# Gated cross-attention and top-2 FFN: another place for the gating and for the copy of the turned gates

## The diff under test

Two lists of steps are put in another order; no operation is added, removed or altered. On VectorE all seven pieces of the gating move behind other steps: slot 1 now starts with the maximum and the first two pieces of the post-processing, and the gating's first piece follows `low_x`. `finish` now stands after three pieces of the gating, where it stood after all seven, and the last four pieces come among the rest of the post-processing. Slots other than slot 1 have no gating and keep their order on VectorE. On ScalarE, in slot 1, the first exponential of the next sequence and the copy of the turned gates now stand ahead of `evacuate_turned`; the other slots keep their order. The waits are those of the operations and move with them.

```diff
--- before.py
+++ after.py
@@ -842,12 +842,14 @@
                         squared(sf, e[2])
                     if j == 2 and third:
                         evacuate_xT(third[0])
-                    if near[-1]:
-                        evacuate_turned(*near[-1])
-                    if near[1]:
+                    if j == 1 and near[1]:
                         exponent(*near[1], 0)
                     if j == 1 and spread(i - 1):
                         gate_rows(i - 1)
+                    if near[-1]:
+                        evacuate_turned(*near[-1])
+                    if j != 1 and near[1]:
+                        exponent(*near[1], 0)
 
             steps(step)
 
@@ -1160,26 +1162,21 @@
                         weighed(sf, pf, pending)
                     if near[-2]:
                         routed(*near[-2])
-                    take(gating)
                     take(top_scores)
                     take(post)
-                    take(gating)
                     take(top_scores)
-                    take(gating)
                     take(post)
-                    take(gating)
                     take(top_scores)
                     if near[-2]:
                         low_x(*near[-2])
                     take(gating)
                     take(gating)
-                    take(gating)
-                    if j == 1 and exists(i - 2) and not last(i - 2):
-                        finish(sf, pf)
                     take(top_scores)
                     if e[0] is not None:
                         gated_or_weighed(sf, pf, e[0])
                     take(gating)
+                    if j == 1 and exists(i - 2) and not last(i - 2):
+                        finish(sf, pf)
                     take(post)
                     take(top_scores)
                     take(post)
```

## The computation

```python
# attention, 16 heads of 8, over LayerNorm(LayerNorm(x)) and LayerNorm(ctx)
x = x + tanh(g_xattn) * attention(layernorm(x), ctx)
# FFN with 8 experts, of which each position takes its best 2
xf = layernorm(x)
logits = xf @ w_router
top_vals, top_idx = top_k(logits, 2)
probs = softmax(top_vals)
h = square(relu(einsum('nc,ecd->ned', xf, w1)))
y_all = einsum('ned,edc->nec', h, w2)
out = x + tanh(g_ffn) * sum(y_all[top_idx] * probs)
```

## The kernel as it stood

| What | Before |
|---|---|
| median of 3 runs | 401.38 us (397.15 to 403.08) |
| profiled execution, its time | 394.16 us |
| its span | 392.3 us |
| PE busy | 335.7 us (86%) |
| DVE busy | 236.9 us (60%) |
| ACT busy | 178.9 us (46%) |
| POOL busy | 105.5 us (27%) |
| granted TensorE clock, mean | 0.87 |

### Profiler output for the unedited kernel

One profiled execution on the slowest core, in us unless ns is written; L12 is line 12 of the kernel. 1 busy time (PEld: TensorE's weight loads), 2 busy tenths in 40 slices (PEclk: granted clock), 3 DMA queues, 4 the chain that ended last, 5 costly groups with the idle time before them and its releaser, 6 DMA issues.

```text
span 392.3 us, 8185 instructions
## 1 busy us (share of the span) xinstructions
PE 335.7 (86%) x2799; PEld 253.9 (65%) x2799; DVE 236.9 (60%) x935; ACT 178.9 (46%) x408; POOL 105.5 (27%) x188
## 2 busy tenths in 40 slices
PE   0869898789999789976999689979997998989693
PEld 0435565566787577855687477857785786677573
DVE  4693857665677456865477456866666566314553
ACT  1333445543745245543555246545654455334352
POOL 6473251434031603161031603150312001200000
PEclk9996989956999669976999869979998899558998
DMA  4411310363355431926055531815191500340000
GB/s 99 141 24 54 90 44 2 70 92 139 124 92 71 149 135 41 121 70 217 4 93 68 162 123 40 124 30 219 37 123 32 217 3 4 92 154 2 1 28 27
DMA packets 18456, 32.95 MB, mean 84 GB/s; under 512 B 4905, under 2 KB 11530, under 8 KB 18416
## 3 DMA queue, kind: packets, MB, share of 16 engines
q1 hardware_dynamic: 14270, 24.45, 24.9%
q0 software_dynamic: 3296, 7.93, 8.5%
q10 hardware_dynamic: 850, 0.05, 0.1%
HBM read 21.04 MB, written 2.21 MB: 59 GB/s over the span
## 4 chain that ended last, share of the span: by engine, by line
PE 36%; DVE 8%; DMA 6%; issue 3%; ACT 2%; POOL 1%; DVEq 0%; POOLq 0%
PE y L585 10%; PE c L532 5%; DMA gb<-gates_scratch 4%; PE s L510 3%; PE h L576 3%; PE ab L488 2%; PE h L577 2%; PE h L578 2%; DMA gates_scratch<-gatesT 2%; PE ab L549 2%; PE ab L556 1%; PE c L543 1%; PE ab L438 1%; DVE y_out L1073 1%; DVE negm L939 1%
## 5 line engine op out<-in xcount | busy, mean ns | idle before, releaser
L939 DVE TENSOR_REDUCE negm<-ab 128x4 f32<-128x308 f32 x128 | 59.5, 476 | 56.0 <-PE ab L488 55.0
L775 ACT ACTIVATE p<-s 77x512 f32<-77x512 f32 x128 | 74.9, 586 | 24.8 <-PE s L510 23.9
L510 PEld LDWEIGHTS s<-qs,ks 104*77 104x77 f32 x512 | 60.8, 168 | 11.0 <-issue 4.9
L585 PE MATMUL y<-w2s,hs 128*128 128x128 f32 x448 | 65.2, 292 | 1.3 <-ACT hs L782 1.3
L510 PE MATMUL s<-qs,ks 104*77 104x128 f32 x512 | 64.3, 254 | 0.1
L585 PEld LDWEIGHTS y<-w2s,hs 128*128 128x128 f32 x448 | 59.8, 207 | 1.8 <-ACT hs L782 1.7
L488 PE MATMUL ab<-ks,qs 96*128 96x312 f32 x128 | 55.0, 431 | 5.0 <-DVE negm L939 2.4
L532 PE MATMUL c<-p,vs 77*32 77x128 f32 x1024 | 54.5, 307 | 0.1
L782 ACT ACTIVATE hs<-u 128x512 f32<-128x512 f32 x56 | 35.1, 628 | 37.1 <-DVE u L1060 35.7
L1227 POOL TENSOR_SCALAR rs<-mv 128x1 f32<-128x1 f32 x32 | 8.0, 250 | 157.8 <-DVE mv L980 157.7
L1060 DVE SCALAR_TENSOR_TENSOR u<-h,gb 128x512 f32<-128x512 f32 x56 | 38.0, 681 | 17.9 <-DMA gb<-gates_scratch 16.0
(11 more groups left out here) (130 smaller groups left out, 525.8 us busy)
## 6 DMA issues: line engine op xcount, KB each, us to landing
gb<-gates_scratch SPq DMA_DIRECT2D x14, 768.0 KB, 5.7
gb<-gates_scratch SPq DMA_DIRECT2D x7, 512.0 KB, 3.8
qs<-q_hi SPq DMA_DIRECT2D x12, 256.0 KB, 5.5
ks<-k_hi SPq DMA_DIRECT2D x60, 39.0 KB
x_res<-in_x_dram POOLq DMA_DIRECT2D x8, 256.0 KB, 7.1
out_dram<-y_out POOLq DMA_DIRECT2D x8, 256.0 KB, 2.8
x_sb<-in_x_dram POOLq DMA_DIRECT2D x6, 256.0 KB, 3.7
qs<-q_lo SPq DMA_DIRECT2D x6, 256.0 KB, 7.7
```

Of the source, the lines that this page charges most:

```text
L510: mm = nc.tensor.matmul(p[0:N, T * i:T * i + T], ks[:, par, c, i, NP * j:NP * j + N], qs[:, par, c, T * j:T * j + T], start=True, stop=True)
L585: mm = nc.tensor.matmul(bank_y[:, D * b:D * b + D], hs[:, e % 2, T * b:T * b + T], w2s[:, e, :], start=(e == 0 and b == 0), stop=(e == E - ...
L775: nc.scalar.activation(p32[:, c, :], src, ACT.Exp).then_inc(p_done, 1)
L939: nc.vector.tensor_reduce(negm[:, :, c], bank_ab[bank][:, 0:J * NP].rearrange("t (i n) -> t i n", n=NP)[:, :, 0:N], AX.X, ALU.max, negate= ...
```

## Measured

The kernel now needs 6.5% less time.

| What | Before | After |
|---|---|---|
| median | 399.26 us of 4 runs (396.55 to 403.08) | 375.93 us of 4 runs (370.32 to 383.19) |
| ratio | | 0.935, 95% interval 0.930 to 0.941 |
| profiled execution, its time | 394.16 us | 371.10 us |
| its span | 392.3 us | 369.3 us |
| VectorE's wait for `gb` | 16.0 us | 4.2 us |

The kernel is 6.5% faster. The medians here hold every run and the ratios leave out the slower ones, as 380.75 and 383.19 us of after, at a lower granted clock.

The account below looks back on a forecast made before the run. It took VectorE as nearly the only limit in the changed slot, with the gates' transfers binding about four rounds of seven. Its sum was 401.4 - 7.6 (earlier copy) - 2 (VectorE) + 1 (clock) = 393 us, range 385 to 401.

Parts of the forecast that it names:

- How many rounds are bound by the gates: Gates' two transfers, 4% and 2% of the chain, some 24 us at 6.7 us a round: about four rounds of seven.
- What one bound round gives: ScalarE's copy of the gates in slot 1 at about 216.5 us, not 218.46: 1.9 us, four times, 7.6 us.
- a loss of 1 us from a TensorE that idles less: TensorE's clock: about 1 us taken off the gain, as less idling may be granted a lower clock.
- The shorter stretch on VectorE: VectorE's critical stretch in slot 1: perhaps 0.3 us shorter in each of seven rounds, 2 us more gain.
- The order of events: Slot 1: gates near 215.9 us, still before xn at 216.44; TensorE turns them at once, ScalarE copies at about 216.5.
- The rival: GpSimd's stores and loads lengthen gates' transfers, ScalarE's delay holds up scores: about 402 us; chance of within 2%, 0.46.

## Afterwards

### Why the prediction was right in direction and too small in size

A round of the kernel has four slots. In slot 1 VectorE makes a group's gates, which go through memory and are first used in slot 2 (the first gated operation), in seven rounds.

The main cause: ScalarE no longer copies the turned gates behind the evacuation of the turned activations, and so they set out on their way through memory 2.1 to 3.1 us earlier against the slot that needs them (rounds 2 to 4). VectorE's waits for the gates fell from 16.0 to 4.2 us. ScalarE's new order alone gave a ratio of 0.942, where the whole change gave 0.935; with its exponential moved and the copy left behind, it was 0.9985. The copy moved without the exponential was not run.

- **How many rounds are bound by the gates: four in seven, from the transfers' 4% and 2% of the chain.** The number came out, by luck. The chain of before reaches back only to 169.7 us, so it covers rounds 3 to 7, and the transfers are on it in rounds 3, 4, 5 and 7. In rounds 3, 5 and 7 (start us, us, what):

```profile
174.27 2.90 DMA gates_scratch<-gatesT
177.19 4.48 DMA gb<-gates_scratch
...
262.65 1.39 DMA gates_scratch<-gatesT
264.05 3.30 DMA gb<-gates_scratch
...
338.54 1.38 DMA gates_scratch<-gatesT
339.94 4.24 DMA gb<-gates_scratch
```

The rounds that gave the time were 2, 3, 4 and 7, with waits of 3.17, 3.55, 3.41 and 2.94 us: their slot 2 gives 17.6 of the 23.0 us by which the span shrank. Round 5 is on the chain, but its wait was 0.87 us and it gave 0.7; round 2 lies ahead of what the chain covers and gave 4.5. A transfer's time on the chain isn't what moving it can save; the wait at its end is nearer to that.
- **What one bound round gives, 1.9 us.** This is the step that failed; it was 4.5, 4.7, 5.7 and 2.8 us. The term was too small for two reasons.
- *The first: how early the copy comes.* 1.9 us was the advance of ScalarE's copy in one round, with the end of the slot left where it was. Against the start of slot 2 the copy moved from 1.26, 1.50 and 0.95 us ahead of it (rounds 2 to 4) to 3.39, 3.90 and 4.04 us, that is by 2.1, 2.4 and 3.1 us. The stretch from slot 2's start to the first gated operation shrank by 2.2, 2.6 and 3.5 us, nearly the same. The advance was 0.2 to 1.2 us more than the sum had.
- *The second, and the larger: what the wait did to TensorE's clock.* In rounds 2 to 4 the rest of slot 2, in which nothing waits for a gate, shrank too, by 2.3, 2.1 and 2.2 us. Before, TensorE had stood idle for 3.38 and 3.06 us in rounds 3 and 4, and late in that time its granted clock fell to the lower of its two levels (1.2 GHz) and stayed there for most of the rest: mean 0.64 to 0.66, and eight products took 2.02 us, after the change 1.10. (In round 2 TensorE was idle for 1.73 us, the clock was at half from the start of the slot on, and its mean behind the wait was 0.66 too.) That the idle time sets this was tested on the kernel before: with TensorE given other products during the wait, and the wait itself left at 3 to 3.7 us, the clock was 1.00 behind it in all three rounds, and the stretch was 1.1 to 2.5 us shorter; the whole kernel, though, took 0.994 of its time (0.987 to 1.002), as two later rounds became 3.6 us longer. The Trainium skill states a rule that agrees: TensorE's clock is gated down to 1.2 GHz when the array idles and is let up to 2.4 GHz by activity ("TensorE: Matmul & The Clock Gate", Part 1, The HAM clock gate). The prediction counted the clock the other way, a loss of 1 us from a TensorE that idles less; the mean clock rose from 0.87 to 0.897. How much of this part a usual execution gains isn't shown: half clock in slot 2 comes without a wait for the gates too. With ScalarE's new order alone, slot 2 of round 5 had no such wait and still took 12.4 us, at 0.70 behind its first gated operation.
- **The shorter stretch on VectorE, 2 us over seven rounds.** Near, and unproven in size. Slot 1 of six rounds lost 3.3 us in all, and 1.6 us with VectorE's order alone, which measured a ratio of 0.985, whose interval (0.971 to 1.000) holds both nothing and more than this.
- **The order of events.** Right: the gates, now made later, were expected 0.5 us ahead of xn, the second LayerNorm's output, and came 0.96 us ahead, and the copy no longer waits for xn.
- **The rival, that GpSimd's transfers take the advance away and ScalarE's delay holds up the scores.** Neither does, but both are there. ScalarE now waits 0.5 us for the turned gates in five rounds, 1.1 and 1.3 us in the two others, and slot 1 of six rounds is 3.3 us shorter in all even so. In rounds 2 to 4 the gates' store landed in 2.9 to 3.0 us before and in 1.4 us after, as it now leaves 0.1 us ahead of them; the first load behind it landed in 3.8, 4.5 and 3.8 us before and in 5.3, 5.8 and 4.6 us after. The collision moved from the one transfer to the other: from store to gated operation it was 6.8, 7.4 and 6.7 us, and after 6.7, 7.2 and at most 6.3. On the kernel before, with GpSimd's loads and store issued a slot later, the store took 1.4 and the load 3.6 us and the ratio was 0.970. The Trainium skill says why the queues don't keep them apart: transfers started by different engines run on the same 16 DMA engines and interleave ("DMA: Bandwidth & Descriptors", Issuing engines are not separate DMA queues). The trace agrees, by these landing times.

Summed anew, by the traces of one execution each: before the first gated operation in rounds 2 to 4, 8.3 us; behind it 6.6 us; round 7's slot 2, 2.8 us; rounds 5 and 6, 1.5 us; slot 1, 3.3 us; the tail, 3.3 us, at a clock of 0.99 and not 0.93; less 2.7 us lost early on. That is 23.0 us, but for rounding. Of the 2.7 us, 1.8 are slot 2 of round 1, at a clock of 0.70 behind its first gated operation and not 1.00. Open is how much of the tail's 3.3 and of the early 2.7 us is the change's, as the clock differs there too without a wait for the gates: in the first stretch, from 20 to 84 us, it was 0.88 before and 0.85 after.

### What to carry to other kernels

In an engine's fixed list, a small copy that starts a long transfer belongs ahead of work that waits for something late, even if its input is thereby made later: here 2 us of delay at the source added 2.4 us of waiting in seven rounds (4.2 us against 1.8 without the delay) and no time that could be measured (ratio 0.935 against 0.942), and a place in the list cost 6%. A wait that leaves TensorE idle is to be priced with the slower matmuls behind it: in three rounds of this kernel, idle for 1.7 to 3.4 us, that was 2.1 to 2.3 us on top of 2.2 to 3.5. Where a transfer that is waited for starts beside large ones, moving it ahead can pass the delay on to the next transfer of its chain. Moving the large ones away took it out in round 4 (5.3 us from copy to use, from 7.0), but a slot later they met other transfers: in the last round the wait grew from 2.9 to 3.9 us.

### What the runs showed of the hardware that was not expected

- The lower clock came late in the idle stretch and outlasted it. In round 4 of before TensorE was idle from 223.6 to 226.7 us; the granted clock was 1.00 from 223.7 to 225.5, 0.50 from 225.7 to 232.3, with TensorE busy for 5.6 of these 6.6 us, and 1.00 again from 232.4 on.
- A wait of 2.30 us for the gates, with TensorE idle for 2.22, was followed by a clock of 0.53 over 11.5 us (round 3, GpSimd's transfers a slot later); waits of 1.45 and 1.20 us in the rounds beside it by 0.94 and 1.00.
- A store of 16 KB took 1.4 us alone and 2.9 to 3.0 us beside three transfers of 116 to 256 KB that had been issued up to 2.4 us before it.
- Removing the lower clock in three rounds, 5.9 us by their windows, left a ratio of 0.994 for the kernel. A gain at the clock in one place isn't kept for certain.
